# Four norms' tiles turned by transposing DMAs of the SP queue instead of by TensorE

### Which function is being tuned?

```python
def _layernorm(x, axis=-1, eps=1e-05):
    m = jnp.mean(x, axis=axis, keepdims=True)
    v = jnp.var(x, axis=axis, keepdims=True)
    return (x - m) / jnp.sqrt(v + eps)
...
    x = x + jnp.tanh(g_xattn[0]) * _L0_xattn_ref(_layernorm(x, axis=-1), ctx_1024, ctx_1024, mask_Bx1xSxS2_ik1, ...)
    x = x + jnp.tanh(g_ffn[0]) * _L0_ffn_ref(_layernorm(x, axis=-1), ...)
    x = x + jnp.tanh(g_xattn[1]) * _L1_xattn_ref(_layernorm(x, axis=-1), ctx_1024, ctx_1024, ...)
    x = x + jnp.tanh(g_ffn[1]) * _L1_ffn_ref(_layernorm(x, axis=-1), ...)
```

### What does the change do?

Each tile is turned by one transposing DMA (`dma_start_transpose`) of the SP queue, from `hm_zs` straight into its columns of `hm_zT`: 128 of them, of 128 x 1024 f16. TensorE's transposes, their PSUM banks and the evictions of ScalarE and VectorE are gone in the four norms (those of the routed experts' gathered rows stay). A tile's buffer of `hm_zs` is free for the next block when the transfer has landed, and readers of a block wait for all of its transfers. SP issues a turn once the low half is done and the block's place in `hm_zT` is free. In attention the load of the mask moves in SP's order.

```diff
@@ -88,7 +88,7 @@
 
 
 
-    SEMS = "x_in0 x_in1 x_in2 x_in3 x_in4 stat mv lv rstd z hi lo turned even odd"
+    SEMS = "x_in0 x_in1 x_in2 x_in3 x_in4 stat mv lv rstd z hi lo even odd"
 
     def __init__(self, nc, ctx, tag, s, K, x, homes):
 
...
@@ -153,7 +153,7 @@
         a, s = self.nc.scalar, self.s
         a.wait_ge(s["z"], n + 1)
         if n >= self.nzs:
-            a.wait_ge(s["turned"], n - self.nzs + 1)
+            a.wait_ge(*self.pair_turned(n // TPB - 1, n % 2))
         a.copy(self.zs[n % self.nzs][:, 0, :], self.z[n % 2][:, :]).then_inc(s["hi"], 1)
 
     def vector_low(self, n):
...
@@ -162,40 +162,28 @@
         zs = self.zs[n % self.nzs]
         v.tensor_tensor(zs[:, 1, :], self.z[n % 2][:, :], zs[:, 0, :], ALU.subtract).then_inc(s["lo"], 1)
 
-    def halves_in(self, bank):
-        return bank[:, :].bitcast(F16).rearrange("p (h k n) -> p h k n", h=2, k=KT)
-
-    def tensor_turn(self, n, bank):
-
-        t_, s = self.nc.tensor, self.s
-        t_.wait_ge(s["lo"], n + 1)
-        out = self.halves_in(bank)
-        for h in range(2):
-            for k in range(KT):
-                mm = t_.transpose(out[:, h, k, :], self.zs[n % self.nzs][:, h, k * P:(k + 1) * P], self.K.id16[:, :])
-        mm.then_inc(s["turned"], 1)
-
-    def turn_out(self, n):
-
-        return self.s["odd" if n % 2 else "even"], n // 2 + 1
-
     def tile_out(self, n):
-        return self.turned(n // TPB)[:, :, :, (n % TPB) * P:(n % TPB + 1) * P]
-
-    def scalar_turned(self, n, bank):
-        a, s = self.nc.scalar, self.s
-        a.wait_ge(s["turned"], n + 1)
-        a.copy(self.tile_out(n), self.halves_in(bank)).then_inc(s["even"], 1)
-
-    def vector_turned(self, n, bank):
-        v, s = self.nc.vector, self.s
-        v.wait_ge(s["turned"], n + 1)
-        v.tensor_copy(self.tile_out(n), self.halves_in(bank)).then_inc(s["odd"], 1)
+        return self.turned(n // TPB)[:, :, :, (n % TPB) * P:(n % TPB + 1) * P].rearrange("p h k n -> p (h k) n")
+
+    def sync_turn(self, n):
+
+        e, s, slot = self.nc.sync, self.s, n % self.nzs
+        e.wait_ge(s["lo"], n + 1)
+        e.dma_start_transpose(self.tile_out(n), self.zs[slot][:, :, :].rearrange("p h d -> p (h d)")
+                              ).then_inc(s["odd" if n % 2 else "even"], 16)
+
+    def pair_turned(self, b, odd):
+
+        return self.s["odd" if odd else "even"], 32 * (b + 1)
+
+    def turned_all(self, engine, b):
+
+        for odd in range(2):
+            engine.wait_ge(*self.pair_turned(b, odd))
 
     def tensor_block(self, b):
 
-        self.nc.tensor.wait_ge(self.s["even"], 2 * b + 2)
-        self.nc.tensor.wait_ge(self.s["odd"], 2 * b + 2)
+        self.turned_all(self.nc.tensor, b)
 
 
 def place(h):
...
@@ -463,7 +451,7 @@
                 for i in range(2 if L0 else 3):
                     at(max(n + turns[0] - early - (2 if L0 or b < 3 else 4) + i, 0), "stats", b, i)
             for t in range(TPB):
-                for lead, what in ((-early, "prepare"), (1 - early, "low"), (0, "turn")):
+                for lead, what in ((-early, "prepare"), (1 - early, "low"), (-1, "turn")):
                     if b:
                         at(n + turns[t] + lead, what, b, t)
                 if L0 and b < NB:
...
@@ -545,10 +533,7 @@
                     mm.then_inc(s["k_mm"], 1)
 
             def piece(what, B, k):
-                if what == "turn":
-                    nm, _, n = whose(B, k)
-                    nm.tensor_turn(n, bank(("turn", B, k), nm.turn_out(n)))
-                elif what == "project":
+                if what == "project":
                     if k == 0:
                         nrm.tensor_block(B)
                         if B == 0:
...
@@ -653,10 +636,6 @@
                                  ).then_inc(s["w_hi"], 1)
                 elif what == "prepare":
                     nm.scalar_high(n)
-                elif what == "turn" and n % 2 == 0:
-                    if B:
-                        e.wait_ge(s["q_mm"], KT * B)
-                    nm.scalar_turned(n, bank_of["turn", B, k])
                 elif what == "project":
                     e.wait_ge(s["q_mm"], KT * B + k + 1)
                     if k == 0 and B >= 2:
...
@@ -952,9 +925,14 @@
                         rows_ahead.nrm.sync_load(0, dst)
                         return
                     nrm.sync_load(B, src)
-                    if L0:
-                        e.wait_ge(s["lim_got"], B)
-                        mask(B)
+                elif what == "limits" and k == 0 and B + 1 < NB:
+                    e.wait_ge(s["lim_got"], B + 1)
+                    mask(B + 1)
+                elif what == "turn" and (B or L0):
+                    nm, _, n = whose(B, k)
+                    if B and k == 0:
+                        e.wait_ge(s["q_mm"], KT * B)
+                    nm.sync_turn(n)
                 elif what == "finish" and k == TPB - 1:
                     if rows_ahead and B == NB - 1:
                         rows_ahead.sync_next()
...
@@ -983,7 +961,7 @@
             for what in plan[-1]:
                 piece(*what)
             for n in range(STEPS):
-                for what in plan[n]:
+                for what in sorted(plan[n], key=lambda what: what[0] != "turn"):
                     piece(*what)
 
         own_steps = count(1)
...
@@ -1172,8 +1145,6 @@
                     mm.then_inc(s["gu_mm"], 1)
                     if b == 0 and f == 3:
                         positions(0)
-                    for t in turning(b, f) if b + 1 < NB else ():
-                        turn((b + 1) * TPB + t)
                 if b + 1 < NB:
                     logits(b + 1)
                 if b == 0:
...
@@ -1460,7 +1412,10 @@
                 if b + 2 < NB:
                     rows(b + 2)
                 if b + 1 < NB:
+                    if b >= 1:
+                        e.wait_ge(s["gu_mm"], FB * b)
                     for t in range(TPB):
+                        nrm.sync_turn((b + 1) * TPB + t)
                         keep_rows((b + 1) * TPB + t)
                 else:
                     X.sync_ahead(H, ids)
...
@@ -1673,16 +1628,13 @@
                     A.tensor_keys(*heads[n], out)
                 elif n < FACTORS:
                     A.tensor_values((n - len(heads)) // 2, n % 2, out)
-                elif n < TURNS:
+                else:
                     m = n - FACTORS
                     e.wait_ge(A.s["w_lo"], 3)
                     split3(nc, out, lambda h, k: map16[0][:, h, k, m * P:(m + 1) * P], lambda h, k: map16[1][:, h, k, :],
                            range(KT)).then_inc(s["c_mm"], 1)
-                else:
-                    A.nrm.tensor_turn(n - TURNS, out)
             e.wait_ge(A.s["v_mm"], 2 * BATCH)
             e.wait_ge(s["c_mm"], KT)
-            e.wait_ge(A.s["turned"], TPB)
 
         def scalar():
             e = nc.scalar
...
@@ -1851,6 +1797,8 @@
             for x in range(3, E):
                 fetch(x)
             A.sync_ahead(X)
+            for t in range(TPB):
+                A.nrm.sync_turn(t)
 
         tensor()
         scalar()
...
@@ -2080,9 +2025,6 @@
 
             for c in range(len(products)):
                 product(c)
-                if c in (5, 6):
-                    turn(2 * (c - 5))
-                    turn(2 * (c - 5) + 1)
             e.wait_ge(s["w_lo"], 2 * len(maps))
             out = bank(("c", NC), (s["c_lo"], NC + 1))
             split3(nc, out[:, :], lambda h, k: f0[:, h, k, 0:P], lambda h, k: wo[:, h, k, :], range(KT)
...
@@ -2250,20 +2178,12 @@
                 e.wait_ge(own, next(own_steps))
                 e.tensor_scalar(nf[:, :], nf[:, :], K.tgw[:, 3:4], 1.0 / PS, ALU.mult, ALU.mult).then_inc(s["ready"], 1)
 
-            def turned(n):
-                b = n // TPB
-                if n % 2:
-                    if b >= 2:
-                        e.wait_ge(s["p_mm"], NJ * (b - 1))
-                    nrm.vector_turned(n, bank_of["turn", n])
-
             def running(b, k):
 
                 if k == 0:
                     if b >= 2:
                         e.wait_ge(s["cz_lo"], KT * (b - 1))
-                    e.wait_ge(s["even"], 2 * b + 2)
-                    e.wait_ge(s["odd"], 2 * b + 2)
+                    nrm.turned_all(e, b)
                     if b % NBB:
                         e.wait_ge(s["scan"], KT * b)
                 e.tensor_tensor_scan(cz[b % 2][:, k, :], nrm.turned(b)[:, 0, k, :], nrm.turned(b)[:, 1, k, :],
...
@@ -2418,6 +2333,10 @@
                 e.wait_ge(s["w_lo"], 2 * (n - 2))
                 F.sync_map(n)
 
+            def turns(b, tiles=range(TPB)):
+                for t in tiles:
+                    nrm.sync_turn(b * TPB + t)
+
             fetch(3)
             fetch(4)
             e.dma_start(r2[:, :, :], I["L1_ffn_router_w2T"].rearrange("(k p) m -> p k m", p=P)
...
@@ -2436,6 +2359,10 @@
                 if 1 <= b < NB - 2:
                     e.wait_ge(*stored(s, NX, b - 1))
```

(42 more changed lines are left out.)

### Where does the old version spend its time?

One profiled execution on the slowest core, in us unless ns is written; L12 is line 12 of the kernel. 1 busy time (PEld: TensorE's weight loads), 2 busy tenths in 40 slices (PEclk: granted clock), 3 DMA queues, 4 the chain that ended last, 5 costly groups with the idle time before them and its releaser, 6 DMA issues. The chain is left out here.

```text
span 2840.7 us, 47238 instructions
## 1 busy us (share of the span) xinstructions
PE 2697.2 (95%) x18014; PEld 1530.0 (54%) x18014; DVE 1632.8 (57%) x2693; ACT 1484.6 (52%) x3650; POOL 1042.2 (37%) x823
## 2 busy tenths in 40 slices
PE   6999988999999999999999989999999999999999
PEld 4555544444444467777777655566444444444444
DVE  7888885755555456655665478887633423333232
ACT  4888885333223256666666479999433222332221
POOL 2445452375455646666666401111102201220111
PEclk9999999999999999999999989999999999999999
DMA  4011104211111279999999710101400000000000
GB/s 156 21 55 50 50 16 146 67 46 49 49 49 35 75 253 293 273 289 287 283 288 293 177 60 31 61 31 50 144 34 1 30 30 30 1 30 30 15 1 30
DMA packets 152320, 277.75 MB, mean 98 GB/s; under 512 B 20000, under 2 KB 28960, under 8 KB 152096
## 3 DMA queue, kind: packets, MB, share of 16 engines
q1 hardware_dynamic: 115232, 207.39, 20.7%
q0 software_dynamic: 36864, 67.34, 11.2%
HBM read 198.86 MB, written 75.89 MB: 97 GB/s over the span
## 5 line engine op out<-in xcount | busy, mean ns | idle before, releaser
L1424 POOL DMA_INDIRECT ids<-sh_tk,sh_su x256 | 269.8, 1054 | 245.6 <-PE sh_gu L55 87.9
L55 PE MATMUL ex_gu<-ex_xT,ex_h 128*128 128x256 f16 x3072 | 347.3, 273 | 1.7 <-ACT ex_xT L1697 1.7
L55 PEld LDWEIGHTS ex_gu<-ex_xT,ex_h 128*128 128x128 f16 x3072 | 301.1, 98 | 51.0 <-ACT ex_xT L1697 1.9
L1829 POOL DMA_INDIRECT xp<-ex_oo,ex_to x128 | 241.8, 1889 | 177.5 <-ACT ex_oo L1731 136.3
L2408 POOL TENSOR_TENSOR fe_prodT<-fe_pp,fe_prodT 128x512 f16<-128x512 f32 x64 | 76.8, 1199 | 604.4 <-ACT fe_prodT L2175 604.4
L533 PE MATMUL at_g<-id,at_p 128*128 128x128 f32 x1280 | 211.8, 290 | 43.7 <-POOL at_p L928 23.7
L1555 DVE SCALAR_TENSOR_TENSOR ex_h<-ring,ex_h 128x1024 f16<-128x1024 f32 x128 | 151.1, 1222 | 151.6 <-ACT ex_h L1545 151.6
L533 PEld LDWEIGHTS at_g<-id,at_p 128*128 128x128 f32 x1280 | 165.6, 170 | 114.3 <-issue 46.7
L701 ACT ACTIVATE at_s<-at_s,at_mx 128x154 f32<-128x154 f32 x512 | 210.3, 416 | 0.0
L927 POOL TENSOR_TENSOR at_p<-at_s,at_rs 128x1024 f32<-128x1024 f32 x64 | 121.5, 1899 | 234.2 <-DVE at_rs L826 234.2
L2319 DVE SCALAR_TENSOR_TENSOR ring<-fe_g,fe_nf,ring 128x512 f32<-128x512 f32 x32 | 24.0, 751 | 293.1 <-PE fe_g L2079 293.1
(11 more groups left out here) (355 smaller groups left out, 5679.9 us busy)
## 6 DMA issues: line engine op xcount, KB each, us to landing
ring<-L_ffn_expert_gate_up_w SPq DMA_DIRECT2D x64, 1024.0 KB, 7.9
ring<-L_ffn_expert_down_w SPq DMA_DIRECT2D x64, 512.0 KB, 8.9
ring<-x SPq DMA_DIRECT2D x24, 1024.0 KB, 5.8
x<-ring SPq DMA_DIRECT2D x16, 1024.0 KB, 5.1
zrows<-hm_zs SPq DMA_DIRECT2D x32, 256.0 KB, 2.0
xp<-ring SPq DMA_DIRECT2D x8, 1024.0 KB, 5.1
out<-ring SPq DMA_DIRECT2D x8, 1024.0 KB, 4.2
ring<-xp SPq DMA_DIRECT2D x7, 1024.0 KB, 5.6
```

The costliest lines, as they stand in the source:

```text
L55: mm = nc.tensor.matmul(out, lhs(a, k), rhs(b, k), start=start and i == 0 and j == 0, stop=stop and i == n - 1 and j == 2)
L1424: e.indirect_dma_start(ids, bass.IndirectOffsetOnAxis(slotu[b % 2][:, t, j:j + 1], 0), pair[b % 2][:, t, j, :], None, bounds_check=SLOTS - ...
L1829: e.indirect_dma_start(dst, bass.IndirectOffsetOnAxis(to[:, n:n + 1], 0), o32[y % 2][:, t, :], None, bounds_check=T + SLOTS - 1, oob_is_er ...
```

### What were the times without the change?

| | |
|---|---|
| median of 3 runs | 2860.1 us (2858.22 to 2868.49) |
| span of the profiled execution | 2840.7 us |
| busy: PE, DVE, ACT, POOL | 95%, 57%, 52%, 37% |
| PE busy on the transposes of the change | 73.8 us |
| attention 0 (40 to 480 us): PE, DVE, ACT busy | 395, 351, 351 us |
| shared stage (480 to 960 us): PE, DVE, ACT busy | 474, 281, 150 us |
| routed experts (960 to 1630 us): PE busy, DMA share | 646 us, 92% |
| attention 1 (1650 to 2000 us): PE, DVE, ACT busy | 320, 290, 306 us |
| fused experts (2060 to 2841 us): PE, DVE, ACT busy | 763, 260, 218 us |
| mean DMA share outside the routed experts and the first 40 us | 6% to 38% |

### What was expected?

TensorE was taken to bound the kernel almost everywhere, busy for 95% of the span. From 2860 us, a gain of 49 us and losses of 11 us gave 2822 us, range 2800 to 2890.

### Did it help?

New time over old: 0.9828, so faster.

The changed kernel takes 2809.07 us (median of four runs, 2807.06 to 2810.95) against 2859.16 us (2857.23 to 2868.49): a ratio of 0.9828, 95% interval 0.9806 to 0.9849, so 50 us or 1.7% faster.

The account below looks back on a forecast made before the run.

Parts of the forecast that it names:

- TensorE's own share: Shared stage and fused experts: 60 turned tiles at 0.44 us of TensorE time each, a gain of 26 us.
- The gain of the attentions: Two attention stages: 64 tiles, counted at 80% of 0.44 us each, a gain of 23 us.
- The discount for TensorE being only 90% busy: Attention stages: TensorE waits partly for others, so only 80% of 0.44 us was counted for each tile.
- The shared stage: Its tiles, among the 60 shared with the fused experts, were to gain 0.44 us each.
- The transfers, 4 us each: Transposing transfers: twice a plain one's 2.0 us; mostly one to four steps of over 5 us ahead of their reader.
- the strongest rival: Transposing transfers take some 10 us each, serially; 14 blocks stall 10 to 20 us, about 3010 us; slower overall 0.28.
- The start, 7 us: Kernel start: turns queue on SP behind loads up to wo; first projection starts near 30, not 23.20: 7 us lost.
- The experts' end, 3 us: End of the expert stage: four transfers must land after the last low halves, so the projection starts about 3 us later.
- The fused experts' first block: First block of the fused experts: 1 us of loss added.

### Why was the prediction right in the total, with several of its sizes off?

The prediction gave 2822 us (2800 to 2890) for the kernel without TensorE's turns; it took 2809 us, 50 us less than before. The main cause is what it named: TensorE is the bound, and it no longer spends 0.44 us on each turned tile. Put back as work that nothing waits for, the 1024 transposes took 43 us of the 50 away again (2852 us). By stages they took back 48.9 of the 68.7 us that the stages had gained where no gap disturbs the count, and in the fused experts the whole gain (729.5 and 90.6 us back to 742.0 and 94.7).

- **TensorE's own share, 0.44 us for each of 60 tiles of the shared stage and the fused experts, 26 us: right for most tiles, too small in sum.** Idle transposes made a shared block 1.8 us longer (4 x 0.45) and the fused blocks 12.5 us (28 x 0.45). The first four tiles of the fused experts were worth 4.1 us, not 1.8: between those transposes TensorE also waited twice 0.97 us for VectorE. With what follows on the shared stage the 60 tiles gained 34.8 us.
- **The gain of the attentions, 23 us by 80% of that price: under-sized.** They gained 21.3 and about 12.6 us (two profiles of before, 348.2 and 351.4 us, against 337.2 us), 34 in all. The discount for TensorE being only 90% busy is not what failed: the transposes alone took back 11.4 and 8.3 us, 0.33 us for each of 60 tiles, where 0.35 had been counted. The step that failed is that the sum had nothing for the evictions, though they leave too. With ScalarE's and VectorE's copies of the PSUM banks put back on top, and the idle transposes moved on by a step to their old places, the attentions took 7.9 and 4.4 us more. In the second attention the trace shows the way: TensorE waited 7.3 us in six waits for such copies to leave a bank, as in the kernel before. In the first its waits did not grow (44.5 us with and without the copies); its products took 7.3 us longer in all, at a granted clock that was lower by 0.04 in three stretches of 40 us, an estimated 4.8 us. Why the clock was lower there is not shown, nor which part belongs to the copies and which to the transposes' place. ScalarE spent 1.0 us on each eviction:

```profile
L188 ACT COPY hm_zT<-at_g x32: 994/1012/1046, 21.1 to 1915.3; 128x1024 f16<-128x1024 f16 x32
```

```profile
L183 ACT COPY at_idle<-at_g x14: 992/994/1032, 1697.4 to 1939.4; 128x1024 f16<-128x1024 f16 x14
```

The first fence is the kernel before, the second the run with the idle evictions (ns, min/median/max): the idle copy is the same size of work.

- **The shared stage: 0.63 us a tile, not 0.44.** A block went from 66.5 to 64.0 us. The idle transposes give back 1.8 of the 2.5; the other 0.7 is not split by a run. TensorE no longer waits in its order for the low half of a tile, 3.2 us in six waits in the trace before, about 0.5 a block:

```profile
PE sh_g L175 <- DVE hm_zs L163: 3.2, 6, 0.5
```

- **The transfers, 4 us each and off the path: right in kind.** Most land in 2.7 to 2.9 us and issue in 1.2. TensorE waits for them three times in the whole kernel: 10.4 us at the start (the row gives no releaser, but issuing them earlier made this wait 4.5 us), 4.8 us at the experts' end and once for less than 1 us. This also decides the strongest rival, of 10 us a tile. The Trainium skill, in "VectorE: DVE Perf Modes", "The three transpose paths", lists 1309 ns for one 128 x 128 block (bf16) by DMA. Eight of these in a row would be an estimated 10.5 us a tile by that page; the trace has 2.9 us for the eight, so they don't follow one another at that price. "Advanced Engine Details and Errata", "X-Bar Transpose (TRN2)", also of the Trainium skill, has transposing transfers as fast as ordinary ones. The trace is near to that and not equal: 2.9 us against 2.0 us for the plain transfer of the same tile.
- **The start, 7 us: 9.8 us.** The turns stand behind 1 MB loads in the queue, as foreseen, and the first projection came 8.4 us later. SP's issue of four of them stretched over 12.15 us, and while TensorE sat idle its granted clock fell, which the sum lacked: the first 24 projection products took 7.79 us in place of 5.34, some of them at the lower level of 1.2 GHz. Three stretches of the kernel after, and one of before (start:end, length, PE busy, granted clock, DMA share, GB/s):

```profile
14.00:21.00 7.00, 6.81 (x32) 1.00 1.01 276
21.00:31.60 10.60, 0.25 (x2) 0.75 1.04 252
31.60:40.00 8.40, 7.79 (x24) 0.70 0.81 276
```

```profile
23.00:31.00 8.00, 5.83 (x36) 1.00 0.63 236
```

Issuing the turns ahead of the other loads brought the projection from 31.6 to 25.9 us, but the total, 2807 us, can't be told from the change's 2809: the first attention took 2.5 us more than without that edit, which may come from the loads that stood later in the queue and is not shown.

- **The experts' end, 3 us: nothing lost.** The projection starts 3.7 us after the last low half instead of 2.4, but the whole stretch from the last down product to it is 35.5 us against 36.1 and 36.8. The fused experts' first block, counted with 1 us, lost nothing either.
- **What the sum lacked: gaps of the shared stage.** Blocks 1 and 2 and the end of the stage hold 26 and 27 us of gaps in two profiles of the changed kernel, none and 16 us in two of the kernel before. They are the stretches where GpSimd issues its routing transfers (indirect ones, which write the rows' places by expert) without a pause: with those of two blocks left out, and all transposing transfers in place, block 2 and the end of the stage lost their gaps (64.0 and 88.7 us) and the time fell to 2794 us. The trains alone are not enough, as the first profile of the kernel before has them and no gap.

The sum, measured: attention 0 -21.3, the shared stage without gaps -18.2 (3.2 + 6 x 2.5), attention 1 -12.6, the fused experts -16.6, the start +9.8, about +10 of gaps (26.6 against 16.4 us); together -49 of the 50 us. The gain of the stages was 69 us where 49 had been forecast; the losses were about 19 where 11 had been, half of them in a place that the sum did not have. These two misses stood against each other, so that 2822 lies as near to 2809 as it does is in part luck. Whether the change makes the gaps longer (16 to 27 us in five profiles that have the transposing transfers and all the routing, 0 and 16 in two without) stays open; only two profiles of the kernel before were taken.

### What carries over to other kernels?

Where TensorE never waits, a turned tile is worth its slot between two products (0.44 us here), and a transposing DMA that lands in 3 us is free if its reader is a step or two away. Count what leaves the other engines too, and look for two ways in which it reaches TensorE: the PSUM banks that it waits for, and the clock that its products get. Evictions put back, with the transposes at their old places, were worth 12 us of the attentions' 34. Look first at the blocks that have nothing to hide a transfer; at the kernel's start the queue of weight loads costs more than the transfer, and the products after the wait ran at a lower clock (0.70 over 8 us here). And profile the kernel before more than once when its profiled time lies outside its timed runs.

### What did the runs show of the hardware?

- A transposing transfer of a 128 x 1024 f16 tile takes 1.23 to 1.25 us of SP's issue and mostly lands in 2.7 to 2.9 us. A plain one of the same tile took 0.32 us of issue before, and 0.57 us right behind a transposing one after. The packets of a transposing transfer are small: those under 512 B rose from 20000 to 155169, and the hardware queue's share of the DMA engines from 20.7% to 27.0%, and no run here singles out a cost of that.

```profile
L172 SPq DMA_TRANSPOSE hm_zT<-hm_zs x96: 1231/1248/5585, 17.8 to 2587.4; - x96
...
DMA to landing us min/median/max: 2.7/2.9/10.5
```

- The maxima, 5.6 us of issue and 10.5 us to landing, belong to the start, where the DMA engines are fully busy (share 1.04) with loads.
- In the gaps of the shared stage TensorE runs one or a few products at a time, some 0.7 us apart, with all inputs ready (after, timeline of TensorE):

```profile
588.68 0.20 PE L55 MATMUL sh_LG<-hm_wgt,hm_zT 128*128 128x65 f16 x1 [0.52 <-issue]
589.37 0.22 PE L55 MATMUL sh_LG<-hm_wgt,hm_zT 128*128 128x65 f16 x2 [0.49 <-issue]
590.07 0.19 PE L55 MATMUL sh_LG<-hm_wgt,hm_zT 128*128 128x65 f16 x1 [0.48 <-issue]
590.80 0.19 PE L55 MATMUL sh_LG<-hm_wgt,hm_zT 128*128 128x65 f16 x1 [0.54 <-issue]
```

That GpSimd's trains of indirect transfers have to do with it is shown by the run without those of two blocks; by what path is open, and instructions that arrive late are only a guess.
